# A gated transformer block on eight cores: every engine's order, and the load order, written anew

## The chip, the cores and the metric

The kernel runs on the 8 cores of one Trainium2 chip, each with its own engines: TensorE (PE in the profile, its weight loads PEld), VectorE (DVE), ScalarE (ACT), GpSimd (POOL) and the DMA-issuing SyncE (SP). A core works on 4 of the 32 batches and never speaks to another core. The metric is the device time of the slowest core, in microseconds (us); lower is better.

## The reference

`x` is (32, 256, 512), the context `ctx` is (32, 256, 512). Block rounding gives each run of 32 numbers along the contracted dimension a power-of-two step from its largest magnitude and rounds to multiples of it.

```
n = layernorm(x)
h = gelu_tanh(einsum('eth,efh->etf', n, ctx))       # scores of each batch
x = x + tanh(g_xattn) * einsum('etf,efh->eth', h, ctx)
n = layernorm(x)
h = gelu(block_round(n) @ block_round(w_fc).T + b_fc)      # 512 -> 2048
x = x + tanh(g_ffn) * (block_round(h) @ block_round(w_proj).T + b_proj)   # 2048 -> 512
```

## The kernel before

There is no scheduler. Each engine has one function in which the calls stand in the order in which that engine runs them, and semaphores tie the engines together. An instruction waits at the head of its engine's queue, with all that is behind it. What the change rewrites is these five written orders (the one of GpSimd is left as it is).

A core's 4 batches are 8 token tiles of 128 tokens (`m` 0 to 7), two per batch `b`. The steps, with the engine that runs each:

- **Attention part, per batch.** VectorE takes the statistics of x (`stats1`), GpSimd finishes them, VectorE (tiles 0 to 3) or ScalarE's `norm1` (tiles 4 to 7) normalizes. TensorE transposes (`turn("xn", m)`) and ScalarE copies the result out (`copy`). TensorE computes `scores(b)` in 16 matmuls, ScalarE applies `gelu1(b)`, TensorE multiplies by the context in `mix(m)`, and VectorE adds the result to x (`residual1(m)`) and takes new statistics (`stats2(b)`). `mix(m)` waits until `residual1(m-2)` has freed its bank.
- **Rounding of x and of w_fc.** ScalarE's `norm2(b)` writes x2n, VectorE finds block maxima (`round_x`). ScalarE takes magnitudes of w_fc (`magnitudes_fc(c)`, five loads `c`), VectorE reduces them (`magic_fc(c)`). TensorE's `turn("xq", m)` and `turn("fc", n)` transpose and round at once by adding and taking away a large number, and `copy` puts them in xqT and fcT. Turns use four PSUM banks in a ring that the list TURNS describes, two turns to one copy; batch 3 of x is rounded on VectorE (`round_x16`) and transposed by DMA.
- **Rounding of w_proj.** `magnitudes_proj(c)` on ScalarE, then `proj_scales`, `proj_int`, `proj_rounded` on VectorE, in two halves; the first multiplication by w_proj waits for both `proj_rounded`.
- **Feed-forward part**, in two token groups `g` of 4 tiles. `fc(g, t)` (TensorE, 4 matmuls, `t` 0 to 15) is followed by `gelu(g, t)` (ScalarE) and the magnitudes of the hidden values (`magnitudes_four(g, c)` for four `t`, `magnitudes(g, n)` for two), which VectorE reduces in `hidden_max(g, 0..3)` and `hidden_scales(g)`. `round_hidden(g, n)` rounds a piece of the hidden values on VectorE (2 instructions), `project(g, n)` and `finish(m)` on TensorE multiply it by w_proj. The last piece of group 0 is rounded by three DMAs that GpSimd issues (`add_magic`, `take_magic`).
- **End.** Tiles 0 to 3 are scaled by ScalarE and added to the output by DMA. Tiles 4 to 7 are finished by `residual2(m)` on VectorE, after `finish(m)`, and each is stored by SyncE with one DMA of 256 KB.

SyncE starts with 27 loads in a fixed order (`load_x`, `load_cols` and `load_rows` for the two layouts of the context, `load_fc`, `load_proj`, the biases).

Of the kernel before, what the change touches and what calls it, by code (L numbers as in the profile page):

```python
# [51 lines left out]
TURNS = [("xn", 0, 1), ("xn", 1, 1), ("xn", 2, 2), ("xn", 4, 2), ("fc", 0, 2), ("fc", 2, 2), ("xn", 6, 2),  # L52
         ("xq", 0, 2), ("fc", 4, 2), ("xq", 2, 2), ("fc", 6, 2), ("fc", 8, 2), ("fc", 10, 2), ("fc", 12, 2),
# [13 lines left out]
def gated_block(nc, x_dram, cols_dram, rows_dram, g_xattn, g_ffn, fc_dram, b_fc, proj_dram, b_proj, out_dram):  # L67
    place = {}

    with ExitStack() as stack:  # L70
# [146 lines left out]
        def _(sp):  # L217
            def load_x(m):
                sp.dma_start(x[:, m, :], x_dram[m // MB, :, m % MB, :]).then_inc(x_in[m], 16)

            def load_cols(b):
                sp.dma_start(cols[:, b], cols_dram[b]).then_inc(cols_in[b], 16)

            def load_rows(b):
                sp.dma_start(rows[:, b], rows_dram[b]).then_inc(rows_in[b], 16)

            def load_fc(c):
                t, end = FC_LOADS[c]
# [8 lines left out]
            def load_fc_bias():  # L237
                sp.dma_start(fc_bias[:], b_fc).then_inc(fc_bias_in, 16)
# [24 lines left out]
            load_fc(2)  # L263
# [112 lines left out]
        def _(pe):  # L376
# [143 lines left out]
            mix(0)  # L520
            turn("xn", 2)
            turn("xn", 3)
            mix(1)
# [15 lines left out]
            turn("fc", 5)  # L539
            turn("xq", 2)  # L540
            turn("xq", 3)
            scores(3)
            turn("fc", 6)
            turn("fc", 7)
            fc(0, 0)
            fc(0, 1)
            mix(4)
# [23 lines left out]
            turn("xq", 4)
            turn("xq", 5)
            for n in range(0, 15):
                fc(1, n)
            project(0, 0)
            fc(1, 15)
# [18 lines left out]
        def _(act):  # L595
# [106 lines left out]
            gelu1(1)  # L702
            norm2(0)
            copy("xn", 4)
            magnitudes_fc(1)
            norm1(3)
            copy("fc", 0)
            magnitudes_fc(2)
            copy("fc", 2)
            copy("xn", 6)  # L710
            norm2(1)
            magnitudes_proj(0)
            copy("xq", 0)
            magnitudes_proj(1)
            copy("fc", 4)
            gelu1(2)
# [29 lines left out]
            copy("fc", 14)  # L746
# [24 lines left out]
        def _(dve):  # L771
# [352 lines left out]
```

## Time and profile before

| | |
|---|---|
| median of 3 runs | 126.69 us (126.11 to 126.95) |
| the profiled execution itself | 126.27 us |
| span of its slowest core (5), first to last instruction | 124.1 us |
| spans of the eight cores | 121.9 to 124.1 us |
| busy share in core 5: TensorE, VectorE, ScalarE, GpSimd | 92%, 83%, 66%, 18% |
| instructions in core 5 | 1644 |

All durations below are from the profiled execution, mostly of core 5. Between its span and its own time lie 2.2 us, and it stands 0.4 us below the median. The rows give the start of a run of like instructions and the time they were busy; since matmuls are pipelined and neighbours overlap by some tens of nanoseconds, the distance between two starts is the better price of a step.

### The profile page before, as it was taken

What the parts mean: (1) busy time and instruction counts of PE and PEld (TensorE: products, weight loads), DVE (VectorE), ACT (ScalarE), POOL (GpSimd) and SP (SyncE); (2) the same over time, 40 slices, a digit from 0 to 9 for tenths busy, and PEclk for the clock granted to TensorE, in tenths of its full rate; (3) what the DMA queues carried; (4) which work ended last, traced back from release to release, by engine and by line L of the source; (5) the groups of instructions that cost most, each with busy time, mean ns of one, the idle gap of its engine ahead of it and who ended that gap; (6) DMA issues with size and microseconds to landing.
All of it is one profiled execution on the core that took longest, in us unless ns stands there. A gap on an engine that the chain in (4) does not pass through costs nothing.

```text
span 124.1 us, 1644 instructions; the slowest of 8 cores (121.9 to 124.1 us)
## 1 busy us (share of the span) xinstructions
PE 114.7 (92%) x576; PEld 68.1 (55%) x576; DVE 102.5 (83%) x170; ACT 81.6 (66%) x95; POOL 22.7 (18%) x48
## 2 busy tenths in 40 slices
PE   4999999999999999999999975999999799999960
PEld 4989757666877864446636533444444244444420
DVE  1534458839984999999999999999999999999980
ACT  4421228699979999999999998689999105300000
POOL 2222042330300000052810000091042000460000
PEclk9999999999999999999999999999999999999999
DMA  2989999999999998200079016649929990099533
GB/s 66 269 236 304 316 297 311 357 325 333 338 315 319 337 359 277 75 3 0 0 141 195 7 23 183 217 80 194 203 41 137 184 181 3 2 116 155 149 114 143
DMA packets 8972, 22.65 MB, mean 183 GB/s; under 512 B 1924, under 2 KB 2436, under 8 KB 8068
## 3 DMA queue, kind: packets, MB, share of 16 engines
q1 hardware_dynamic: 6128, 17.31, 43.0%
q0 software_dynamic: 2832, 5.24, 26.4%
q8 instruction: 4, 0.07, 0.2%
q14 instruction: 4, 0.03, 0.1%
q10 hardware_dynamic: 4, 0.00, 0.0%
HBM read 14.95 MB, written 3.15 MB: 146 GB/s over the span
## 4 chain that ended last, share of the span: by engine, by line
DVE 59%; PE 23%; issue 8%; ACT 3%; DMA 3%; POOL 1%; POOLq 0%
DVE hq L991 13%; PE ps_h L419 9%; DVE projT L925 6%; DVE hq L999 5%; DVE projT L887 4%; PE ps_t L391 4%; PE ps_o L437 4%; DVE habs L944 3%; DVE xmax L816 3%; DVE fcT L864 3%; DVE hmax L947 3%; DMA x<-x_dram 3%; DVE x L1011 2%; DVE x L789 2%; PE ps_t L405 2%
## 5 line engine op out<-in xcount | busy, mean ns | idle before, releaser
L457 PE MATMUL ps_h<-xqT,fcT 128*128 128x512 bf16 x96 | 22.9, 379 | 2.2 <-ACT xqT L608 1.2
L457 PEld LDWEIGHTS ps_h<-xqT,fcT 128*128 128x128 bf16 x96 | 9.1, 98 | 15.0 <-issue 2.0
L642 ACT ACTIVATE hid<-ps_h,fc_bias 128x512 f32<-128x512 f32 x24 | 15.9, 688 | 1.7 <-PE ps_h L457 1.7
L991 DVE TENSOR_TENSOR hq<-hid,hinv 128x1024 int16<-128x1024 f32 (+3 forms) x13 | 16.9, 1300 | 0.0
L419 PE MATMUL ps_h<-norm,ctx 128*128 128x256 f32 x64 | 14.7, 383 | 0.2 <-ACT norm L608 0.2
L473 PE MATMUL ps_t<-projT,hq 128*128 128x512 bf16 x64 | 14.6, 379 | 0.0
L419 PEld LDWEIGHTS ps_h<-norm,ctx 128*128 128x128 f32 x64 | 12.0, 192 | 2.7 <-ACT norm L608 1.1
L437 PE MATMUL ps_o<-ctx,act 128*128 128x512 f32 x28 | 13.1, 596 | 0.0
L669 ACT ACTIVATE habs<-hid 128x2048 bf16<-128x2048 bf16 x6 | 11.5, 1909 | 0.2
L864 DVE TENSOR_TENSOR fcT<-fcT 128x512 bf16<-128x512 bf16 (+5 forms) x25 | 8.1, 323 | 3.3 <-ACT fcT L675 2.6
L473 PEld LDWEIGHTS ps_t<-projT,hq 128*128 128x128 bf16 x64 | 6.3, 98 | 7.5
L775 DVE BATCH_NORM_STATS2 bn<-x 128x6 f32<-128x512 f32 x8 | 5.2, 688 | 6.1 <-DMA x<-x_dram 6.0
L405 PEld LDWEIGHTS ps_t<-eye,fc_raw 128*128 128x128 f32 x64 | 8.0, 141 | 3.7 <-issue 1.0
L999 DVE TENSOR_TENSOR hq<-hq,hstep 128x1024 bf16<-128x1024 int16 (+3 forms) x13 | 9.5, 733 | 0.4
L405 PE MATMUL ps_t<-eye,fc_raw 128*128 128x128 f32 x64 | 9.6, 273 | 0.0
L503 PE MATMUL ps_o<-magic 128*128 128x128 bf16 x58 | 7.0, 313 | 1.8 <-DVE magic L1016 1.8
L473 PE MATMUL ps_o<-projT,hq 128*128 128x512 bf16 x32 | 7.6, 379 | 0.7 <-DVE hq L999 0.7
L608 ACT CAST fcT<-ps_t 128x1024 bf16<-128x1024 f32 x8 | 8.0, 1003 | 0.0
L608 ACT COPY norm<-ps_t 128x1024 f32<-128x1024 f32 (+1 forms) x5 | 4.2, 839 | 5.8 <-PE ps_t L391 5.8
L675 ACT ACTIVATE fcT<-fc_raw 128x2048 bf16<-128x2048 bf16 (+1 forms) x5 | 7.9, 1575 | 0.0
L437 PEld LDWEIGHTS ps_o<-ctx,act 128*128 128x128 f32 x28 | 5.2, 190 | 4.8 <-issue 4.3
L816 DVE TENSOR_REDUCE xmax<-x2n 128x32 f32<-128x1024 f32 x4 | 7.6, 1893 | 0.2 <-issue 0.2
(98 smaller groups left out, 193.7 us busy)
## 6 DMA issues: line engine op xcount, KB each, us to landing
fc_raw<-w_fc_dram SPq DMA_DIRECT2D x3, 1024.0 KB, 24.0
x<-x_dram SPq DMA_DIRECT2D x8, 256.0 KB, 9.1
ctx<-cols_dram SPq DMA_DIRECT2D x4, 512.0 KB, 14.7
ctx<-rows_dram SPq DMA_DIRECT2D x4, 512.0 KB, 19.0
proj_front<-w_proj_dram SPq DMA_DIRECT2D x2, 1024.0 KB, 21.9
proj_tail<-w_proj_dram SPq DMA_DIRECT2D x2, 1024.0 KB, 27.3
x<-y_bias POOLq DMA_DIRECT2D x2, 1024.0 KB, 9.6
out_dram<-x SPq DMA_DIRECT2D x8, 256.0 KB, 2.8
```

Of the source, the lines that this page charges most:

```text
L405: pe.matmul(whole[:, k, :], src[:, k * P:(k + 1) * P], eye[:], is_transpose=True, start=(k == 0), stop=False)
L419: mm = pe.matmul(scores_bank(b, c), cols[:, b, k, c * P:(c + 1) * P], xnT[:, b % RING, k, :], start=(k == 0), stop=(k == KT - 1))
L437: mm = pe.matmul(ps_o[:, m % MIX_RING, :], act1[:, b, c, m % MB * P:(m % MB + 1) * P], rows[:, b, c, :], start=(c == 0), stop=(c == FT - 1))
L457: mm = pe.matmul(hidden_bank(g, t), fcT[:, k, t * P:(t + 1) * P], xqT[:, k, TOK * g:TOK * (g + 1)], start=(k == 0), stop=(k == KT - 1))
L473: mm = pe.matmul(result_bank(GT * g + m), hq[g][:, t, m * P:(m + 1) * P], projT[:, t, :], start=(t == 0), stop=(t == HT - 1))
L608: nc.scalar.copy(dst.rearrange("p k (c n) -> p c k n", c=count), ps_t[:, bank:bank + count]).then_inc(copied, 1)
L642: nc.scalar.activation(hid[g][:, t, :], hidden_bank(g, t), ACT.Gelu, bias=fc_bias[:, t:t + 1]).then_inc(gelu_done, 1)
L669: nc.scalar.activation(habs[g][:, n % RING], upper(hid[g][:, HC * c:HC * (c + 1), :]), ACT.Abs).then_inc(habs_ready, 2)
L816: nc.vector.tensor_reduce(xmax[:].rearrange("p (m q) -> p m q", m=MB), src.rearrange("p m i q -> p m q i"), AX_X, ALU.max, apply_absolute_ ...
L864: nc.vector.tensor_tensor(low, low, high, ALU.max).then_inc(fcmax_done, 1)
L991: nc.vector.tensor_tensor(hq[g][:, at, tok].bitcast(I16), hid[g][:, at, tok], hinv[:, tok].unsqueeze(1).broadcast_to([P, end - t, tok.stop ...
L999: nc.vector.tensor_tensor(hq[g][:, at, tok], hq[g][:, at, tok].bitcast(I16), hstep[:, tok].unsqueeze(1).broadcast_to([P, end - t, tok.stop ...
```

## The change

The same instructions are issued on every engine, with the same shapes and waits; only their order differs, in five places: the list TURNS, and the written orders of SyncE, TensorE, ScalarE and VectorE. No function is added. The core of the diff:

```diff
-TURNS = [("xn", 0, 1), ("xn", 1, 1), ("xn", 2, 2), ("xn", 4, 2), ("fc", 0, 2), ("fc", 2, 2), ("xn", 6, 2),
-         ("xq", 0, 2), ("fc", 4, 2), ("xq", 2, 2), ("fc", 6, 2), ...
+TURNS = [("xn", 0, 1), ("xn", 1, 1), ("xn", 2, 2), ("xn", 4, 2), ("fc", 0, 2), ("xn", 6, 2), ("fc", 2, 2),
+         ("xq", 0, 2), ("xq", 2, 2), ("fc", 4, 2), ("fc", 6, 2), ...
@@ SyncE
+            load_x(2)
             load_x(3)
-            load_x(2)
...
+            load_x(7)
             load_cols(1)
             load_fc(0)
             load_rows(1)
-            load_x(7)
             load_x(6)
             load_fc(1)
-            load_fc(2)
+            load_fc_bias()
             load_cols(2)
             load_proj(0)
             load_proj(1)
             load_cols(3)
+            load_fc(2)
+            load_rows(2)
             load_fc(3)
...
@@ TensorE
             mix_first()
-            mix(0)
             turn("xn", 2)
             turn("xn", 3)
+            mix(0)
             mix(1)
             scores(1)
             turn("xn", 4)
             turn("xn", 5)
             mix(2)
+            mix(3)
             turn("fc", 0)
             turn("fc", 1)
-            mix(3)
-            turn("fc", 2)
-            turn("fc", 3)
             turn("xn", 6)
             turn("xn", 7)
             scores(2)
+            turn("fc", 2)
+            turn("fc", 3)
             turn("xq", 0)
             turn("xq", 1)
-            turn("fc", 4)
-            turn("fc", 5)
+            scores(3)
             turn("xq", 2)
             turn("xq", 3)
-            scores(3)
...
@@ VectorE
             hidden_scales(0)
             hidden_magic()
-            proj_int(3)
+            round_hidden(0, 0)
+            hidden_max(1, 0)
+            round_hidden(0, 1)
             proj_rounded(1)
-            hidden_max(1, 0)
-            round_hidden(0, 0)
-            round_hidden(0, 1)
...
```

**ScalarE, the middle of the program.** `act<-ps_h` is gelu1(3), `hid` a gelu of group 0, `projT` a magnitudes_proj, `fcT<-fc_raw` a magnitudes_fc, `habs` a magnitudes_four, and the CASTs are copies. Before, from magnitudes_fc(3) and gelu1(3) on, 12 rows:

```order
L675 ACTIVATE fcT<-fc_raw 128x4x4x128 [waits fc_in3]
L624 ACTIVATE act<-ps_h 128x512 [waits s_ready]
L647 ACT_TABLE_LOAD
L647 ACTIVATE spare<-power 128x1 [waits spare_done]
L608 CAST fcT<-ps_t 128x2x4x128 [waits turned]
L642 ACTIVATE hid_49<-ps_h,fc_bias 128x512 [waits h_ready,fc_bias_in]
L642 ACTIVATE hid_49<-ps_h,fc_bias 128x512 [waits h_ready]
L681 ACTIVATE projT<-proj_tail 128x16x128 [waits proj_in2]
L675 ACTIVATE fcT<-fc_raw 128x4x4x128 [waits fc_in4]
L642 ACTIVATE hid_49<-ps_h,fc_bias 128x512 [waits h_ready] x2
L669 ACTIVATE habs_53<-hid_49 128x2048 [waits gelu_done,o_ready]
L681 ACTIVATE projT<-proj_tail 128x16x128 [waits proj_in3]
```

ScalarE at the same place now, from the table load behind gelu1(3) on:

```order
L642 ACT_TABLE_LOAD
L642 ACTIVATE spare<-power 128x1 [waits spare_done]
L603 CAST xqT<-ps_t 128x2x4x128 [waits turned]
L670 ACTIVATE fcT<-fc_raw 128x4x4x128 [waits fc_in3]
L637 ACTIVATE hid_49<-ps_h,fc_bias 128x512 [waits h_ready,fc_bias_in]
L637 ACTIVATE hid_49<-ps_h,fc_bias 128x512 [waits h_ready]
L676 ACTIVATE projT<-proj_tail 128x16x128 [waits proj_in2]
L637 ACTIVATE hid_49<-ps_h,fc_bias 128x512 [waits h_ready] x2
L664 ACTIVATE habs_53<-hid_49 128x2048 [waits gelu_done,o_ready]
L670 ACTIVATE fcT<-fc_raw 128x4x4x128 [waits fc_in4]
L603 CAST fcT<-ps_t 128x2x4x128 [waits turned]
L676 ACTIVATE projT<-proj_tail 128x16x128 [waits proj_in3]
```

Behind gelu1(3) now stand a copy into xqT, magnitudes_fc(3), and (behind magnitudes_fc(4)) the copy of turns fc 4 and 5; the row behind the last one is the copy of fc 6 and 7, which before was the one behind the table load.

**TensorE, from the end of a w_fc turn over scores(2).** `norm` rows of L391 are the turns xn 6 and 7, L419 is scores(2). Before, with the end of turn fc 3 in front:

```order
L406 MATMUL ps_t<-magic,fcexp 128x512
L407 MATMUL ps_t<-minus,fcexp 128x512
L391 MATMUL ps_t<-eye,norm 128x128 [waits xn_scalar,copied]
L391 MATMUL ps_t<-eye,norm 128x128 x3
L391 MATMUL ps_t<-eye,norm 128x128 [waits xn_scalar,copied]
L391 MATMUL ps_t<-eye,norm 128x128 x3
L419 MATMUL ps_h<-norm,ctx 128x256 [waits act1_ready,cols_in2,copied]
L419 MATMUL ps_h<-norm,ctx 128x256 x7
L405 MATMUL ps_t<-eye,x2n 128x128 [waits minus_ready,xexp_done,copied]
L405 MATMUL ps_t<-eye,x2n 128x128 x3
```

TensorE at the same place now, with the end of turn fc 1 in front:

```order
L406 MATMUL ps_t<-magic,fcexp 128x512
L407 MATMUL ps_t<-minus,fcexp 128x512
L391 MATMUL ps_t<-eye,norm 128x128 [waits xn_scalar,copied]
L391 MATMUL ps_t<-eye,norm 128x128 x3
L391 MATMUL ps_t<-eye,norm 128x128 [waits xn_scalar,copied]
L391 MATMUL ps_t<-eye,norm 128x128 x3
L419 MATMUL ps_h<-norm,ctx 128x256 [waits act1_ready,cols_in2,copied]
L419 MATMUL ps_h<-norm,ctx 128x256 x7
L405 MATMUL ps_t<-eye,fc_raw 128x128 [waits fcexp_done,copied]
L405 MATMUL ps_t<-eye,fc_raw 128x128 x3
```

Turns xn 6 and 7 now follow the turns fc 0 and 1, and the turns fc 2 and 3 stand behind scores(2), where the turns xq 0 and 1 were. In the same way the turns fc 4 and 5 and xq 2 and 3, ahead of scores(3) before, are behind it now.

**VectorE, the end of the program.** `x<-ps_h` and `x<-ps_t` with three inputs are residual2(4) to (7), L991 and L999 (L984 and L992 now) the two halves of a round_hidden(1, n). Before:

```order
L991 TENSOR_TENSOR hq_52<-hid_50,hinv 128x4x256 [waits hinv_done]
L999 TENSOR_TENSOR hq_52<-hq_52,hstep 128x4x256 [waits hint_done]
L1011 SCALAR_TENSOR_TENSOR x<-ps_h,gate,x 128x512 [waits bias_added1,y_ready]
L991 TENSOR_TENSOR hq_52<-hid_50,hinv 128x4x128 [waits hinv_done]
L999 TENSOR_TENSOR hq_52<-hq_52,hstep 128x4x128 [waits hint_done]
L991 TENSOR_TENSOR hq_52<-hid_50,hinv 128x2x128 [waits hinv_done]
L999 TENSOR_TENSOR hq_52<-hq_52,hstep 128x2x128 [waits hint_done]
L991 TENSOR_TENSOR hq_52<-hid_50,hinv 128x2x128 [waits hinv_done]
L999 TENSOR_TENSOR hq_52<-hq_52,hstep 128x2x128 [waits hint_done]
L1011 SCALAR_TENSOR_TENSOR x<-ps_h,gate,x 128x512 [waits y_ready]
L1011 SCALAR_TENSOR_TENSOR x<-ps_t,gate,x 128x512 [waits y_ready] x2
```

VectorE at the same place now:

```order
L992 TENSOR_TENSOR hq_52<-hq_52,hstep 128x4x256 [waits hint_done]
L1004 SCALAR_TENSOR_TENSOR x<-ps_h,gate,x 128x512 [waits bias_added1,y_ready]
L984 TENSOR_TENSOR hq_52<-hid_50,hinv 128x4x256 [waits hinv_done]
L992 TENSOR_TENSOR hq_52<-hq_52,hstep 128x4x256 [waits hint_done]
L1004 SCALAR_TENSOR_TENSOR x<-ps_h,gate,x 128x512 [waits y_ready]
L984 TENSOR_TENSOR hq_52<-hid_50,hinv 128x4x128 [waits hinv_done]
L992 TENSOR_TENSOR hq_52<-hq_52,hstep 128x4x128 [waits hint_done]
L984 TENSOR_TENSOR hq_52<-hid_50,hinv 128x2x128 [waits hinv_done]
L992 TENSOR_TENSOR hq_52<-hq_52,hstep 128x2x128 [waits hint_done]
L984 TENSOR_TENSOR hq_52<-hid_50,hinv 128x2x128 [waits hinv_done]
L992 TENSOR_TENSOR hq_52<-hq_52,hstep 128x2x128 [waits hint_done]
L1004 SCALAR_TENSOR_TENSOR x<-ps_t,gate,x 128x512 [waits y_ready] x2
```

residual2(4) has moved ahead of round_hidden(1, 6), and residual2(5) from behind all rounding to behind that one.

## Rows read from the trace of the kernel before

**Rows 1.** The page, busy time of each engine (us, share of span, instructions).

```profile
PE 114.7 (92%) x576; PEld 68.1 (55%) x576; DVE 102.5 (83%) x170; ACT 81.6 (66%) x95; POOL 22.7 (18%) x48
```

**Rows 2.** Windows: stretch, its length, busy us per engine, granted clock, DMA share, GB/s.

```profile
18.97:43.44 24.47, 24.47 (x133) 19.01 (x134) 19.09 (x45) 22.14 (x23) 3.90 (x12) 1.00 0.99 331
43.44:76.22 32.78, 31.59 (x153) 16.96 (x151) 31.82 (x51) 32.17 (x38) 5.51 (x10) 1.00 0.42 108
```

**Rows 3.** Timeline of TensorE: start us, busy us, line, operation [idle before, releaser].

```profile
16.83 1.04 PE L391 MATMUL ps_t<-eye,norm 128*128 128x128 f32 x8
...
18.97 3.72 PE L419 MATMUL ps_h<-norm,ctx 128*128 128x256 f32 x16 [0.24 <-ACT norm L608]
...
39.98 3.62 PE L419 MATMUL ps_h<-norm,ctx 128*128 128x256 f32 x16
...
43.44 0.60 PE L405 MATMUL ps_t<-eye,fc_raw 128*128 128x128 f32 x4
...
45.17 1.89 PE L457 MATMUL ps_h<-xqT,fcT 128*128 128x512 bf16 x8
...
72.39 1.90 PE L457 MATMUL ps_h<-xqT,fcT 128*128 128x512 bf16 x8 [0.87 <-ACT fcT L608]
...
77.27 1.90 PE L457 MATMUL ps_h<-xqT,fcT 128*128 128x512 bf16 x8 [1.24 <-ACT xqT L608]
...
98.83 1.90 PE L473 MATMUL ps_o<-projT,hq 128*128 128x512 bf16 x8 [0.67 <-DVE hq L999]
```

**Rows 4.** Timeline of ScalarE, the same columns.

```profile
41.70 1.94 ACT L675 ACTIVATE fcT<-fc_raw 128x2048 bf16<-128x2048 bf16 x1
...
43.70 0.60 ACT L624 ACTIVATE act<-ps_h 128x512 f32<-128x512 f32 x1
...
44.31 1.28 ACT L647 ACT_TABLE_LOAD   x1
...
45.72 0.99 ACT L608 CAST fcT<-ps_t 128x1024 bf16<-128x1024 f32 x1
...
46.61 1.27 ACT L642 ACTIVATE hid<-ps_h,fc_bias 128x512 f32<-128x512 f32 x2
...
52.26 0.69 ACT L642 ACTIVATE hid<-ps_h,fc_bias 128x512 f32<-128x512 f32 x1 [0.18 <-PE ps_h L457]
...
76.22 0.99 ACT L608 CAST xqT<-ps_t 128x1024 bf16<-128x1024 f32 x1
```

**Rows 5.** DMA issue of the fourth w_fc load: its start, then microseconds to landing.

```profile
15.29 0.74 SPq L229 DMA_DIRECT2D fc_raw<-w_fc_dram  x1
...
fc_raw<-w_fc_dram SPq DMA_DIRECT2D x1, 1024.0 KB, 24.0
```

**Rows 6.** Timeline of VectorE around the first rounding of the hidden values.

```profile
76.34 0.69 DVE L944 TENSOR_TENSOR habs<-habs 128x1024 bf16<-128x1024 bf16 x1
...
80.23 2.28 DVE L925 TENSOR_TENSOR projT<-proj_tail,pinv 128x2048 int16<-128x2048 f32 x1
...
82.55 2.58 DVE L931 TENSOR_TENSOR projT<-projT,pstep 128x4096 bf16<-128x4096 int16 x1
...
85.05 0.68 DVE L942 TENSOR_TENSOR hmax<-habs 128x1024 bf16<-128x1024 bf16 x1
...
85.66 2.28 DVE L991 TENSOR_TENSOR hq<-hid,hinv 128x2048 int16<-128x2048 f32 x1
...
89.11 2.29 DVE L991 TENSOR_TENSOR hq<-hid,hinv 128x2048 int16<-128x2048 f32 x1
```

**Rows 7.** Timeline of VectorE, its last two instructions.

```profile
119.09 1.42 DVE L1011 SCALAR_TENSOR_TENSOR x<-ps_t,gate,x 128x512 f32<-128x512 f32 x2
```

**Rows 8.** Last stores, us to landing: first and last two of core 5, last two of core 0.

```profile
out_dram<-x SPq DMA_DIRECT2D x1, 256.0 KB, 2.0
...
out_dram<-x SPq DMA_DIRECT2D x2, 256.0 KB, 2.6
...
out_dram<-x SPq DMA_DIRECT2D x2, 256.0 KB, 3.0
```

More of the change, by code:

```diff
@@ L572, in _ @@
             turn("xq", 5)
-            for n in range(0, 15):
+            for n in range(0, 16):
                 fc(1, n)
             project(0, 0)
-            fc(1, 15)
             project(0, 1)
@@ L702, in _ @@
             gelu1(1)
+            copy("xn", 4)
             norm2(0)
-            copy("xn", 4)
             magnitudes_fc(1)
@@ L707, in _ @@
             copy("fc", 0)
-            magnitudes_fc(2)
[L709 to L716, printed above, removed]
+            copy("xn", 6)
+            magnitudes_proj(0)
+            norm2(1)
+            magnitudes_proj(1)
+            gelu1(2)
+            copy("fc", 2)
+            copy("xq", 0)
+            magnitudes_fc(2)
+            gelu1(3)
+            load_gelu()
             copy("xq", 2)
             magnitudes_fc(3)
-            gelu1(3)
-            load_gelu()
-            copy("fc", 6)
             gelu(0, 0)
@@ L728, in _ @@
             magnitudes_four(0, 0)
+            magnitudes_fc(4)
+            copy("fc", 4)
             magnitudes_proj(3)
+            copy("fc", 6)
+            gelu(0, 4)
             norm2(2)
-            gelu(0, 4)
             gelu(0, 5)
@@ L737, in _ @@
             copy("fc", 10)
+            magnitudes_four(0, 1)
             gelu(0, 8)
-            magnitudes_four(0, 1)
+            copy("fc", 12)
             gelu(0, 9)
+            copy("fc", 14)
             gelu(0, 10)
-            copy("fc", 12)
             gelu(0, 11)
@@ L752, in _ @@
             copy("xq", 4)
-            for n in range(0, 5):
+            for n in range(0, 4):
                 gelu(1, n)
             magnitudes_four(1, 0)
-            for n in range(5, 12):
+            for n in range(4, 12):
                 gelu(1, n)
             magnitudes_four(1, 1)
-            gelu(1, 12)
             magnitudes_four(1, 2)
-            gelu(1, 13)
-            gelu(1, 14)
+            for n in range(12, 16):
+                gelu(1, n)
             magnitudes(1, 6)
-            gelu(1, 15)
             magnitudes(1, 7)
@@ L1039, in _ @@
             proj_int(0)
-            magic_fc(3)
             proj_int(1)
+            magic_fc(2)
             residual1(4)
+            proj_rounded(0)
             residual1(5)
             stats2(2)
-            magic_fc(4)
+            magic_fc(3)
+            hidden_max(0, 0)
             residual1(6)
@@ L1048, in _ @@
             stats2(3)
-            hidden_max(0, 0)
+            magic_fc(4)
+            proj_scales(1)
             round_x(2)
-            proj_scales(1)
+            round_x(3)
+            hidden_max(0, 1)
             proj_int(2)
-            hidden_max(0, 1)
-            round_x(3)
-            proj_rounded(0)
             hidden_max(0, 2)
+            proj_int(3)
             hidden_max(0, 3)
@@ L1059, in _ @@
             hidden_magic()
-            proj_int(3)
+            round_hidden(0, 0)
+            hidden_max(1, 0)
+            round_hidden(0, 1)
             proj_rounded(1)
-            hidden_max(1, 0)
-            round_hidden(0, 0)
-            round_hidden(0, 1)
             hidden_max(1, 1)
+            round_hidden(0, 2)
             hidden_max(1, 2)
-            round_hidden(0, 2)
             hidden_max(1, 3)
             hidden_scales(1)
-            for n in range(0, 7):
+            for n in range(0, 6):
                 round_hidden(1, n)
             residual2(4)
+            round_hidden(1, 6)
+            residual2(5)
             round_hidden(1, 7)
```

30 lines of the change are left out of this document (11 added, 19 removed).

## The prediction

> **What bounds the kernel now.** I read the busy shares first [rows 1]: TensorE 92%, VectorE 83%, ScalarE 66%. By them TensorE is the bound and ScalarE has room. The shares are means over stages, so next come two windows [rows 2]. From 19 to 43 us TensorE has no idle time (24.47 of 24.47 us), and the DMA queues are full at 331 GB/s. From 43 to 76 us ScalarE is busy for 32.17 of 32.78 us, more than TensorE with 31.59. The third view is the timeline: there TensorE waits three times after 19 us, twice for a copy of ScalarE (0.87 us at 72.4, 1.24 us at 77.3) and once for VectorE (0.67 us at 98.8) [rows 3]. So three engines hand the end from one to the next: TensorE, then ScalarE up to the copy of xq 4 and 5 that frees fc(1, 0), then TensorE again in fc(1, .) and the multiplications by w_proj. VectorE runs beside them with hardly a pause, and has its say only where its slack is used up. The sum below goes by this chain: start of scores(1), start of scores(3), that copy, fc(1, 0), last matmul, last store.
>
> **Step 1, TensorE up to scores(3): it comes 2.6 us sooner.** Turns xn 2 and 3 now stand ahead of mix(0). Two turns take 0.87 us (1.04 busy less the 0.17 by which the last matmul trails), a mix of batch 0 as long, so the copy behind the turns starts 0.86 us sooner. It held scores(1) back until 18.97; now TensorE's own queue does, free at 16.83 + 0.87 + 0.86 = 18.56: -0.41 us [rows 3]. From there to scores(3) it took 39.98 - 18.97 = 21.01 us, and nothing waited. In the new order fc 4 and 5 and xq 2 and 3 stand behind scores(3); a pair of such turns costs 45.17 - 43.44 = 1.73 us, so 3.46 us leave the stretch. One gap enters: scores(2) now comes directly behind the turns xn 6 and 7 and must wait for their copy. From the start of such turns to the scores that need them it took 18.97 - 16.83 = 2.14 us with mix(1) for cover; the turns themselves take 0.87, so 1.27 us are idle. scores(3) then starts at 18.56 + 21.01 - 3.46 + 1.27 = 37.38. gelu1(3) follows the start of scores(3) by 43.70 - 39.98 = 3.72 us [rows 3, 4]: 41.10 us, against 43.70.
>
> **Step 2, ScalarE up to the copy of xq 4 and 5: it comes 1.4 us later.** From gelu1(3) to that copy it took 76.22 - 43.70 = 32.52 us [rows 4]. Every item of it stays. Three join, which ran before gelu1(3) until now: the copy of xq 2 and 3, the copy of fc 4 and 5 (0.89 us each, 46.61 - 45.72) and magnitudes_fc(3). The last stood 2.00 us before gelu1(3); its own pitch, by the 1.94 us it is busy and the 0.1 us by which neighbours overlap (0.99 busy against 0.89), is 1.84. Together 3.6 us, at 41.10 + 32.52 + 3.6 = 77.2. Waits come on top, since TensorE and ScalarE now run nearly level here: I walked both queues with these pitches, and found gelu(0, 3) at 0.15, the copy of fc 14 and 15 at 0.3 and gelu(0, 11) at 0.2 us behind their matmuls, less what gaps there were, in all 0.4. The copy starts at 77.6. From it to fc(1, 0) it is 77.27 - 76.22 = 1.05 us: fc(1, 0) at 78.65, 1.4 us later than now. The bounds of this term are TensorE's own work below, and one wait per handover above; both are rivals.
>
> **Step 3, TensorE to its last matmul: 0.84 us come back.** The gap at 98.83 (0.67 us in the row, 0.84 counted from the start-to-start pitch of 0.216 us per matmul) was a wait for round_hidden(0, 2), and with TensorE later it closes, if VectorE is on time. So the last matmul comes 1.4 - 0.84 = 0.55 us later.
>
> **What VectorE must cover.** It waits for the last magnitudes of group 0, which end about when the copy starts, 77.7. hidden_max(0, 3), hidden_scales(0) and hidden_magic take 80.23 - 76.34 = 3.9 us less the head of hidden_max(0, 3), already in it; one rounding is 89.11 - 85.66 = 3.45, a hidden_max(1, 0) 0.61, a proj_rounded 85.05 - 82.55 = 2.5 [rows 6]. The change moves proj_rounded(1) behind two roundings: 77.7 + 3.9 + 3.45 + 0.61 + 3.45 + 2.5 = 91.6. project(0, 0) waits for it and is due at 78.65 + 64 x 0.216 = 92.5. So the move costs nothing with 0.9 us to spare; before, that operand lay ready 5.2 us ahead (85.05 against a start at 90.2). proj_int(3), 2.2 us, now runs ahead of the last hidden_max, beside ScalarE's late stretch. Further back, mix(6) waits for residual1(4), now behind magnitude work in VectorE's queue: by my walk it is ready 2 us ahead.
>
> **The loads.** fc 2 moves behind four others. In the place it takes, the fourth w_fc load landed at 15.29 + 24.0 = 39.3 us [rows 5]; with 1 MB less ahead of it (3.2 us at 331 GB/s) about 36.2. magnitudes_fc(2) wants it at 38.4, and ScalarE has 0.8 us of slack behind that before gelu1(3). Even if the place decides and not the bytes, 39.3 costs 0.1 us. The swap of x 2 and 3 helps VectorE by less than one bn_stats, in a stretch where TensorE is still behind; x 7 taken ahead delays cols 1 by 0.25 MB or 0.8 us; it had landed by 18.97 at the latest, so this costs between nothing and 1.2 us, and I take nothing.
>
> **The residuals and the last stores.** Before, three residual2 ran together at the end, and stores 5, 6 and 7 went out within 1.4 us [rows 7]. Now residual2(4) and (5) go out while TensorE still has 3 us and more of work; VectorE then ends its rounding about 1.3 us ahead of the last finish, and the last instruction is bound by finish(7) both ways. The gain is in the store: the first store, alone, landed in 2.0 us, the last two on this core in 2.6 (median), on core 0 in 3.0 [rows 8]. With one store fewer in the pack I take 0.5 us off, between 0 and 1.0. The Trainium skill ("DMA: Bandwidth & Descriptors", Anatomy of one DMA) puts the fixed part of a DMA at about 2.0 us whatever else goes on. By that the neighbours cost nothing and the spread would give 0, for 127.2 us in the end; the rows above, with 2.0 alone and up to 3.0 in a pack, speak against it.
>
> **Sum.** +1.4 - 0.84 - 0.5 = +0.06 us on the profiled execution's 126.27, whose 2.2 us outside the 124.1 of the span I leave as they are. That execution is 0.42 us under the median of the runs, so I predict 126.7 us for the median, no change. A measurement of this kernel can tell about 1% from no change, 1.27 us.
>
> **Rivals.**
> - *ScalarE doesn't bind.* If its pitches shrink where it isn't waited for, TensorE alone sets fc(1, 0). From scores(3) it took 77.27 - 39.98 = 37.29 us; 3.46 us are added, the 0.87 us wait goes: 37.38 + 39.88 = 77.26, as before. Then 0.84 and 0.5 come off whole: -1.35, 125.3 us. For it: ScalarE's share over the span is just 66% [rows 1]. Against: the window says 98% busy [rows 2].
> - *Lockstep, slower.* Between gelu1(3) and the copy of xq 4 and 5 ScalarE takes up eight results that by my walk come less than 0.3 us before it is free. If TensorE is a little late to each, each costs a wait as at 52.26, 0.18 us [rows 4]: 8 x 0.18 = 1.44 us more. It decides from the point at which TensorE is 0.3 us late, and gives 128.1 us.
> - *VectorE becomes the bound.* proj_rounded(1) has 0.9 us to spare. If VectorE is 1.5 us late there, TensorE waits 0.6 us: 127.3 us. For it: VectorE is full in this stretch. Against: its late work starts from the same ScalarE row as TensorE's, so both shift together.
>
> **How the numbers follow.** The forecast, with its own range of 125.7 to 127.6, has 0.60; ScalarE not binding 0.22, lockstep 0.11, VectorE 0.07. The range to hold 8 in 10 takes in the first two cases: 125.2 to 127.8. Faster by over 1% needs less than 125.4: 0.23, nearly all of it the first rival. Slower by over 1% needs more than 128.0: 0.10. Between: 0.67.
>
> **What would show it.** In the profile after: scores(1) 0.4 us sooner relative to mix_first, an idle gap of 1.2 to 1.3 us before scores(2), gelu1(3) near 41.1, a wait for ScalarE at fc(0, 14) of over 1 us, fc(1, 0) near 78.6 (all on a core that starts as this one did), no wait at project(0, 2), and a last store that lands under 2.6 us. A fc(1, 0) at or before 77.3 makes me wrong on the fast side; a TensorE wait at project(0, 0) shows VectorE.

## The result: 0.8 us faster, and the profile after

The changed kernel took 125.22 us (median of 20 runs; 124.49 to 126.25 but for one) where the kernel before took 126.03 us beside it. The ratio is 0.9945, with a 95% interval of 0.992 to 0.9969. That is under the 1% of 1.27 us, but it is not nothing, and the forecast of no change missed it; 125.22 lies at the lower edge of the range (125.2 to 127.8). The profiled execution took 126.25 us, its cores 121.5 to 123.5 us, the slowest core 0.

Some executions, on some chips most, had a pair or a die of the cores at a granted clock near 0.83; from here on kernels are compared by the mean span of the cores whose clock was above 0.95, with a 95% interval (a core counts once for each execution, so "34 cores" are 34 such spans). By that measure the changed kernel has 122.10 ± 0.10 us in these 20 runs. The cores of the kernel before were recorded beside the experiments, on other chips: 122.84 ± 0.16, 122.89 ± 0.19 and 123.03 ± 0.29 us on three of them, where the changed kernel, run on the first and the third, has 122.17 and 122.09. So the gain is 0.7 us on one chip and 0.9 on the other.

Page of the changed kernel, core 0, the busy line and the chain, against [rows 1]: the shares are nearly the same, and a fifth of the chain is now loads of w_fc.

```profile
PE 112.6 (91%) x569; PEld 65.9 (53%) x576; DVE 102.7 (83%) x170; ACT 81.8 (66%) x95; POOL 24.1 (20%) x48
...
PE 54%; DMA 19%; SPq 11%; ACT 9%; issue 3%; DVE 1%; ACTq 0%
```

Core 0 is a core with late loads, so the steps are read first on core 3 (span 122.4 us, no wait for a load). TensorE there, against [rows 3]; the columns are those of [rows 3]:

```profile
18.24 3.62 PE L419 MATMUL ps_h<-norm,ctx 128*128 128x256 f32 x16
...
27.88 1.04 PE L391 MATMUL ps_t<-eye,norm 128*128 128x128 f32 x8
28.75 3.62 PE L419 MATMUL ps_h<-norm,ctx 128*128 128x256 f32 x16
...
35.68 3.62 PE L419 MATMUL ps_h<-norm,ctx 128*128 128x256 f32 x16
...
72.15 1.89 PE L457 MATMUL ps_h<-xqT,fcT 128*128 128x512 bf16 x8 [1.53 <-ACT hid L637]
...
76.93 1.90 PE L457 MATMUL ps_h<-xqT,fcT 128*128 128x512 bf16 x8 [1.16 <-ACT xqT L603]
...
91.02 1.89 PE L473 MATMUL ps_o<-projT,hq 128*128 128x512 bf16 x8
...
97.92 1.89 PE L473 MATMUL ps_o<-projT,hq 128*128 128x512 bf16 x8
```

The second and third rows decide the case: the turns xn 6 and 7 start at 27.88, and scores(2) follows at 28.75, which is their own length of 0.87 us: no wait shows. The waits at fc(0, 14) and at fc(1, 0) are where the prediction wanted them (1.53 and 1.16 us), and project(0, 2) at 97.92 waits for nothing.

ScalarE on core 3, against [rows 4]: gelu1(3), the table load, the copy that now follows it, and the copy of xq 4 and 5.

```profile
39.40 0.60 ACT L619 ACTIVATE act<-ps_h 128x512 f32<-128x512 f32 x1 [0.27 <-PE ps_h L419]
40.01 1.28 ACT L642 ACT_TABLE_LOAD   x1
...
41.41 0.99 ACT L603 CAST xqT<-ps_t 128x1024 bf16<-128x1024 f32 x1
...
75.88 0.99 ACT L603 CAST xqT<-ps_t 128x1024 bf16<-128x1024 f32 x1
```

Cores 0, 1, 2 and 4 differ from it in one thing, late loads that they don't make up for (cores 5, 6 and 7 have waits of 0.2 to 1.2 us too, and swallow them). ScalarE on core 0, columns as above, has three waits for DMA, where no core of the kernel before had one in the two windows of [rows 2]:

```profile
24.93 1.06 ACT L670 ACTIVATE fcT<-fc_raw 128x1024 bf16<-128x1024 bf16 x1 [0.85 <-DMA fc_raw<-w_fc_dram]
...
30.89 1.91 ACT L676 ACTIVATE projT<-proj_front 128x2048 bf16<-128x2048 bf16 x1 [1.67 <-DMA proj_front<-w_proj_dram]
...
38.68 1.91 ACT L670 ACTIVATE fcT<-fc_raw 128x2048 bf16<-128x2048 bf16 x1 [0.38 <-DMA fc_raw<-w_fc_dram]
...
40.50 0.58 ACT L619 ACTIVATE act<-ps_h 128x512 f32<-128x512 f32 x1
```

On core 1 it is the first load of w_fc:

```profile
20.06 1.06 ACT L670 ACTIVATE fcT<-fc_raw 128x1024 bf16<-128x1024 bf16 x1 [1.80 <-DMA fc_raw<-w_fc_dram]
```

Such waits hold the copies behind them. On core 0 TensorE waits in turn, at fc(0, 0):

```profile
43.77 1.67 PE L457 MATMUL ps_h<-xqT,fcT 128*128 128x512 bf16 x7 [1.10 <-ACT xqT L603]
```

Windows of core 0 over scores(1) to fc(0, 0) and on to the copy of xq 4 and 5, against [rows 2], same columns. In the first the queues stay full (share 1.00) and TensorE loses 1.6 us of 26.73; in the second ScalarE is busy for 32.45 of 33.09 us.

```profile
17.04:43.77 26.73, 25.12 (x124) 18.21 (x126) 20.74 (x43) 22.25 (x25) 4.86 (x15) 1.00 1.00 326
43.77:76.86 33.09, 31.28 (x157) 17.47 (x158) 31.92 (x56) 32.45 (x36) 6.83 (x10) 1.00 0.52 138
```

VectorE on core 3, its last rounding and residuals, against [rows 6, 7]:

```profile
80.82 2.29 DVE L984 TENSOR_TENSOR hq<-hid,hinv 128x2048 int16<-128x2048 f32 x1
...
88.63 2.29 DVE L924 TENSOR_TENSOR projT<-projT,pstep 128x4096 bf16<-128x4096 int16 x1
...
111.79 0.74 DVE L1004 SCALAR_TENSOR_TENSOR x<-ps_h,gate,x 128x512 f32<-128x512 f32 x1
...
114.31 0.75 DVE L1004 SCALAR_TENSOR_TENSOR x<-ps_h,gate,x 128x512 f32<-128x512 f32 x1
...
117.98 1.61 DVE L1004 SCALAR_TENSOR_TENSOR x<-ps_t,gate,x 128x512 f32<-128x512 f32 x2 [0.55 <-PE ps_t L473]
```

The same chain, cut into the stretches of the prediction and measured from start to start (us). "Quiet" is the mean of cores 3, 5, 6 and 7; the column before is core 5's, and the others agree with it to 0.1 but for the first and the last row.

| stretch | before | forecast | after, quiet | after, core 0 |
|---|---|---|---|---|
| scores(0) to scores(1) | 8.27 | 7.86 | 7.87 | 8.35 |
| scores(1) to scores(3) | 21.01 | 18.82 | 17.46 | 18.49 |
| scores(3) to gelu1(3) | 3.72 | 3.72 | 3.76 | 4.97 |
| gelu1(3) to the copy of xq 4, 5 | 32.52 | 36.5 | 36.48 | 36.36 |
| that copy to fc(1, 0) | 1.05 | 1.05 | 1.05 | 1.05 |
| fc(1, 0) to VectorE's end | 43.25 | 42.4 | 42.65 | 42.66 |
| VectorE's end to the span's | 3.6 (mean 3.8) | 3.1 | 3.05 | 2.93 |
| sum | 113.4 | 113.5 | 112.3 | 114.8 |

On cores 0 and 6 the record of the first matmul of fc(1, 0) is missing; its start is taken one matmul (0.216 us) ahead of the second.

### The profile page after: what moved, and what is told of

The parts are those of the page before. It is cut to its first block, busy times and chain, and to the rows that moved or that the text cites. A ratio compares the mean times of both kernels' runs of the same rounds, so it can differ in the third digit from the quotient of the medians.

```text
span 123.5 us, 1637 instructions; the slowest of 8 cores (121.5 to 123.5 us)
## 1 busy us (share of the span) xinstructions
PE 112.6 (91%) x569; PEld 65.9 (53%) x576; DVE 102.7 (83%) x170; ACT 81.8 (66%) x95; POOL 24.1 (20%) x48
## 4 chain that ended last, share of the span: by engine, by line
PE 54%; DMA 19%; SPq 11%; ACT 9%; issue 3%; DVE 1%; ACTq 0%
DMA fc_raw<-w_fc_dram 19%; PE ps_h L457 14%; PE ps_t L473 11%; PE ps_o L473 6%; PE ps_t L457 6%; PE ps_h L473 6%; PE ps_t L405 4%; PE ps_o L437 4%; SPq L219 4%; ACT hid L637 2%; SPq L222 2%; PE ps_t L407 2%; PE ps_t L406 2%; SPq L232 2%; ACT habs L653 2%
## 5 line engine op out<-in xcount | busy, mean ns | idle before, releaser
L457 PE MATMUL ps_h<-xqT,fcT 128*128 128x512 bf16 x91 | 21.8, 379 | 4.2 <-ACT xqT L603 2.5
L984 DVE TENSOR_TENSOR hq<-hid,hinv 128x1024 int16<-128x1024 f32 (+3 forms) x13 | 16.9, 1300 | 0.0
L419 PE MATMUL ps_h<-norm,ctx 128*128 128x256 f32 x64 | 14.7, 383 | 1.0 <-issue 0.8
L419 PEld LDWEIGHTS ps_h<-norm,ctx 128*128 128x128 f32 x64 | 11.8, 190 | 3.8 <-ACT norm L603 1.5
L992 DVE TENSOR_TENSOR hq<-hq,hstep 128x1024 bf16<-128x1024 int16 (+3 forms) x13 | 9.8, 755 | 0.4
L457 PE MATMUL ps_t<-xqT,fcT 128*128 128x512 bf16 x32 | 7.6, 379 | 0.0
L306 POOL TENSOR_SCALAR rstd<-mv 128x2 f32<-128x2 f32 x4 | 1.5, 386 | 30.3 <-DVE mv L792 30.3
## 6 DMA issues: line engine op xcount, KB each, us to landing
proj_tail<-w_proj_dram SPq DMA_DIRECT2D x2, 1024.0 KB, 29.9
```

What stands on the lines that cost most here:

```text
L419: mm = pe.matmul(scores_bank(b, c), cols[:, b, k, c * P:(c + 1) * P], xnT[:, b % RING, k, :], start=(k == 0), stop=(k == KT - 1))
L457: mm = pe.matmul(hidden_bank(g, t), fcT[:, k, t * P:(t + 1) * P], xqT[:, k, TOK * g:TOK * (g + 1)], start=(k == 0), stop=(k == KT - 1))
L984: nc.vector.tensor_tensor(hq[g][:, at, tok].bitcast(I16), hid[g][:, at, tok], hinv[:, tok].unsqueeze(1).broadcast_to([P, end - t, tok.stop ...
L992: nc.vector.tensor_tensor(hq[g][:, at, tok], hq[g][:, at, tok].bitcast(I16), hstep[:, tok].unsqueeze(1).broadcast_to([P, end - t, tok.stop ...
```

## The experiments

Theory A is that the forecast's gap before scores(2) doesn't exist, which is worth 1.3 us. The rivals put the 0.8 us elsewhere: in the load order, in the last residuals, or in ScalarE not binding. Five kernels take the change apart; the rest try to do better with what they showed.

**The changed kernel again**, as the base on the chip of the next three experiments.

> The changed kernel as it is, for the comparisons on this chip. Expected by every theory: 0.4 to 1.0 us under the kernel before, as already measured (ratio 0.9945).

122.17 ± 0.22 us (34 cores), the kernel before 122.84 ± 0.16: -0.7 us. In its profiled execution the last stretch, from VectorE's end, takes 3.4 us in the mean of the eight cores (2.9 to 3.9), not 3.05.

**The wait that the prediction charged**, put in by hand: scores(2) waits for the copy of turns xn 6 and 7.

```diff
-                pe.wait_ge(copied, TURN["xn", MB * (b + 1) - 1] + 1)
+                pe.wait_ge(copied, TURN["xn", 7 if b == 2 else MB * (b + 1) - 1] + 1)
```

> The changed kernel with one wait more: scores(2) waits for the copy of turns xn 6 and 7, as the prediction wrongly supposed it does (it needs only xn 4 and 5). Theory A (this supposed wait is what failed in step 1, the rest of the chain was sized right): scores(2) starts 1.2 to 1.3 us later after scores(1), 11.8 us instead of 10.5, gelu1(3) and fc(1, 0) move by as much, and the time is 1.0 to 1.3 us above the changed kernel, that is 0.3 to 0.6 us above the kernel before. Theory B (ScalarE has slack that swallows it, and the gain came from the stores): less than 0.4 us above the changed kernel.

122.99 ± 0.58 us (8 cores), 0.8 ± 0.6 us above the changed kernel; so few cores at full clock are too few to tell 1.2 us from 0.4, and the profile has to decide. TensorE of core 2, turns xn 6 and 7, scores(2), scores(3):

```profile
27.89 1.04 PE L391 MATMUL ps_t<-eye,norm 128*128 128x128 f32 x8
...
30.06 3.72 PE L419 MATMUL ps_h<-norm,ctx 128*128 128x256 f32 x16 [1.14 <-ACT norm L603]
...
37.09 3.62 PE L419 MATMUL ps_h<-norm,ctx 128*128 128x256 f32 x16
```

The gap is there now: 1.14 us in the row, 1.30 from start to start (30.06 - 27.89 against 0.87), scores(1) to scores(3) is 18.84 us where the prediction had 18.82, and from scores(1) to fc(1, 0) it takes 60.1 us on both cores of the profile at full clock, 1.4 us more than on quiet cores of the changed kernel. So the size was right, and the wait itself was what the kernel doesn't have.

**The load order of before** in the changed kernel.

```diff
-            load_x(2)
             load_x(3)
+            load_x(2)
...
-            load_x(7)
...
+            load_x(7)
             load_x(6)
             load_fc(1)
-            load_fc_bias()
+            load_fc(2)
...
-            load_fc(2)
-            load_rows(2)
             load_fc(3)
+            load_rows(2)
+            load_fc_bias()
             load_proj(2)
-            load_rows(3)
             load_fc(4)
+            load_rows(3)
```

> The changed kernel with the order of loads of the kernel before. Theory A (the new load order puts loads behind ScalarE's need on some cores, 0.5 to 1.9 us of waits there on six of eight): those waits go, the spread of the cores shrinks, and the slowest core is 0.3 to 1.0 us faster than in the changed kernel. Theory B (the new loads cost nothing, as predicted, or help through x 7): within 0.2 us, or slower because rows of the context or w_proj now come late.

123.38 ± 0.27 us (36 cores): 1.2 us slower than the changed kernel and 0.5 us slower than the kernel before. ScalarE's wait on core 3, the largest; all six cores at full clock wait for the two first loads of w_proj, 0.8 to 2.5 us in all:

```profile
31.42 1.91 ACT L676 ACTIVATE projT<-proj_front 128x2048 bf16<-128x2048 bf16 x1 [2.47 <-DMA proj_front<-w_proj_dram]
```

The expectation was wrong here. ScalarE's new order takes the first load of w_proj at 29.9 us on a quiet core; before it was taken at 34.1. The new load order takes 1 MB of w_fc out from ahead of it, and that is what lets it land in time on most cores. One wait did go, as expected: with x 7 back behind them, none of the six cores waits for the first load of w_fc any more. Loads and ScalarE's order are one edit, and neither should be costed alone.

**The old places of residual2(4) and (5)** in the changed kernel, twice, on two chips.

```diff
-            for n in range(0, 6):
+            for n in range(0, 7):
                 round_hidden(1, n)
             residual2(4)
-            round_hidden(1, 6)
-            residual2(5)
...
+            residual2(5)
```

> The changed kernel with residual2(4) and (5) where they were: (4) behind round_hidden(1, 6), (5) behind all rounding. Theory A (spreading them pays through the last store alone): VectorE ends 0 to 0.3 us later, the time from the end of VectorE's last instruction to the end of the span grows from about 3.0 to 3.8 us, the total is 0.5 to 1.0 us above the changed kernel. Theory B (the pack of stores costs nothing, only fixed completion counts): within 0.2 us.

> The changed kernel with the old places of residual2(4) and (5) once more, since in the first runs the cores of one die or both were disturbed. By the undisturbed die of those (VectorE's end 42.7 us after fc(1, 0) as in the changed kernel, 2.8 to 3.1 us from there to the end) Theory B now leads: within 0.2 us of the changed kernel. Theory A (the pack of stores costs when all eight cores store at once): 0.3 to 0.8 us above it.

122.01 ± 0.19 and 121.96 ± 0.19 us (40 cores each), the first level with the 122.17 of the changed kernel on the same chip. VectorE of core 3 in the second shows why, residual2(4), (5), then (6) and (7):

```profile
112.84 0.74 DVE L1004 SCALAR_TENSOR_TENSOR x<-ps_h,gate,x 128x512 f32<-128x512 f32 x1
...
115.88 0.75 DVE L1004 SCALAR_TENSOR_TENSOR x<-ps_h,gate,x 128x512 f32<-128x512 f32 x1
117.20 1.61 DVE L1004 SCALAR_TENSOR_TENSOR x<-ps_t,gate,x 128x512 f32<-128x512 f32 x2 [0.58 <-PE ps_t L473]
```

In the kernel before the last three ran back to back because VectorE was late with its rounding ([rows 7] has the last two; residual2(5) starts at 118.43). In the changed kernel it is early (it idles 0.58 us before the last pair), so the stores are apart wherever residual2(5) stands.

**The new places alone**, in the kernel before (the same diff with its signs turned).

> The kernel before with the new place of residual2(4) and (5) alone. Here VectorE has no time to spare at the end, so residual2(5) ahead of the last roundings pushes round_hidden(1, 9) from 118.5 to about 119.2 us on the clock of the profile before, and finish(7) by 0 to 0.3 us. Theory A (a pack of three stores delays the last one): from VectorE's end to the end of the span falls from a mean of 3.8 to 3.0 to 3.4 us in undisturbed runs, net -0.2 to -0.6 us. Theory B (the stores cost the same packed or not): that stretch stays, net 0 to +0.3 us.

123.04 ± 0.20 us (48 cores) beside 122.89 ± 0.19 on the same chip; the ratio of whole executions is 0.9998 (0.9922 to 1.0073). In the profiled execution VectorE ends 0.1 us later after fc(1, 0) and the rest of the span falls to 2.8 to 3.6 us on its four cores at full clock, as theory A had it, but the time doesn't move. So the residuals are not the gain, in either kernel; why the shorter stretch of that one execution isn't seen in the mean is open.

**Turns xn 2 and 3 ahead of mix(0), alone**, in the kernel before.

```diff
             mix_first()
-            mix(0)
             turn("xn", 2)
             turn("xn", 3)
+            mix(0)
```

> The kernel before with turns xn 2 and 3 ahead of mix(0) alone. Step 1 of the prediction, first part: from scores(0) to scores(1) 7.86 instead of 8.27 us and nothing else changes in the chain (58.3 us to fc(1, 0), 43.25 us to VectorE's end), so -0.4 us. Rival: ScalarE's norm1(2) waits for GpSimd anyway and passes the wait on, 0 us.

122.40 ± 0.21 us (48 cores): -0.5 ± 0.3 us, and scores(0) to scores(1) takes 7.85 us on its quiet cores. This first part of step 1 was right (0.4 us by the chain), and by itself it is about half of the 0.8 us.

**Lighter ScalarE late in group 0.** gelu(0, 12) ahead of magnitudes_four(0, 2), the copy of xq 4 and 5 ahead of magnitudes(0, 7), and proj_rounded(1) ahead of round_hidden(0, 1).

```diff
             gelu(0, 11)
-            magnitudes_four(0, 2)
             gelu(0, 12)
+            magnitudes_four(0, 2)
             gelu(0, 13)
...
-            magnitudes(0, 7)
             copy("xq", 4)
+            magnitudes(0, 7)
```

> The changed kernel with ScalarE's stage shortened where TensorE waits for it: gelu(0, 12) ahead of magnitudes_four(0, 2), the copy of xq 4 and 5 ahead of magnitudes(0, 7), and on VectorE proj_rounded(1) ahead of round_hidden(0, 1). Theory A (ScalarE's queue sets fc(1, 0), step 2): from gelu1(3) to that copy 35.5 instead of 36.5 us, fc(1, 0) 1.0 us sooner, and since VectorE then becomes the bound at the end about 0.5 us under the changed kernel. Rival (VectorE is as tight already at project(0, 0) and at the last roundings): the 1.0 us sooner is lost there and the time is within 0.2 us of the changed kernel.

122.82 ± 0.13 us (52 cores), level with the kernel before on this chip and 0.9 us slower than the changed kernel with the old tail there (121.96). TensorE on core 3:

```profile
72.45 1.02 PE L457 MATMUL ps_h<-xqT,fcT 128*128 128x512 bf16 x4 [1.35 <-ACT hid L637]
...
76.32 1.90 PE L457 MATMUL ps_h<-xqT,fcT 128*128 128x512 bf16 x8 [1.10 <-ACT xqT L603]
```

The wait only moved from fc(0, 14) to fc(0, 15), which needs the bank that gelu(0, 13) frees, and the copy came 0.07 us sooner. VectorE, which wants the magnitudes that were put back, waits, and with no pause behind that it ends 42.9 us after fc(1, 0) instead of 42.65:

```profile
77.25 0.69 DVE L937 TENSOR_TENSOR habs<-habs 128x1024 bf16<-128x1024 bf16 x1 [0.83 <-ACT habs L653]
```

**Three more, on another chip** (the kernel before has 124.42 ± 0.13 us there): norm2(1) ahead of magnitudes_proj(0), so that the wait for w_proj has work ahead of it; both gelu(0, 12) and (0, 13) ahead of magnitudes_four(0, 2), with the other two edits above; and both together.

```diff
-            magnitudes_proj(0)
             norm2(1)
+            magnitudes_proj(0)
```

> The changed kernel with ScalarE's norm2(1) ahead of magnitudes_proj(0), which waits for a load on the cores whose loads are late. Theory A (on the slower cores ScalarE's waits for w_proj and w_fc loads are what the changed order pays): the wait for proj_front shrinks from up to 1.7 to at most 0.3 us, VectorE's wait before round_x(1) (1 to 3 us) shrinks too, cores without late loads are the same to 0.1 us, and the mean core is 0.1 to 0.3, the slowest 0.2 to 0.8 us under the changed kernel. Rival (ScalarE catches those waits up before gelu1(3)): within 0.1 us.

> The first try at a lighter ScalarE moved one gelu and found that fc(0, 15) then waits for gelu(0, 13) and the copy for its turn. Here gelu(0, 12) and (0, 13) both stand ahead of magnitudes_four(0, 2), the copy of xq 4 and 5 ahead of magnitudes(0, 7), proj_rounded(1) ahead of round_hidden(0, 1). Theory A (ScalarE's queue and this round trip set fc(1, 0)): from gelu1(3) to the copy 35.4 to 35.7 instead of 36.5 us, no wait of TensorE at fc(0, 14) or (0, 15), fc(1, 0) 0.8 to 1.0 us sooner, and 0.4 to 0.8 us of it kept at the end, where VectorE becomes the bound. Rival (VectorE takes it all): within 0.2 us of the changed kernel.

> Both of the edits before together. By theory A 0.6 to 1.2 us under the changed kernel, ratio to the kernel before about 0.986; by the rivals no more than 0.2 us under the changed kernel.

The changed kernel itself wasn't run on this chip, so these stand against the kernel before and against one another. The means are 123.33 ± 0.20 (norm2 first, ratio 0.9916, 0.9863 to 0.9969), 124.14 ± 0.23 (two gelus) and 123.82 ± 0.18 us (both; 0.9973, 0.9938 to 1.0009). With two gelus gelu1(3) to the copy falls from 36.48 to 35.74 us, 0.74 us as hoped, which shows that ScalarE did bind this stretch. It comes back at the end, and in two ways. On most cores fc(1, 0) to VectorE's end grows from 42.5 (norm2 first) to 42.9 us, the last pair of residual2 waits for nothing, and the last stores take 3.5 to 4.6 us after it: VectorE, which doesn't gain from an earlier fc(1, 0), is the bound. On one core of the two gelus and on four of both edits together that stretch is 43.3 to 44.2 us, and there it is TensorE: it now idles 1.95 us in one piece ahead of fc(1, 0) (in the changed kernel 1.16 there and 1.53 at fc(0, 14)), and then the granted clock falls to 0.50, its lower level of 1.2 GHz, for up to 3 us. Core 5 and then core 7 of both together, fc(1, 0) and (1, 1) with what follows; the second row of core 5 is its window from 77 to 78 us:

```profile
76.05 3.23 PE L457 MATMUL ps_h<-xqT,fcT 128*128 128x512 bf16 x8 [1.95 <-ACT xqT L603]
77.00:78.00 1.00, 1.00 (x4) 0.39 (x3) 0.97 (x2) 0.39 (x1) 0.00 (x0) 0.50 0.00 0
118.63 1.61 DVE L1004 SCALAR_TENSOR_TENSOR x<-ps_t,gate,x 128x512 f32<-128x512 f32 x2 [1.08 <-PE ps_t L473]
```

```profile
76.89 1.90 PE L457 MATMUL ps_h<-xqT,fcT 128*128 128x512 bf16 x8 [1.96 <-ACT xqT L603]
118.27 1.53 DVE L1004 SCALAR_TENSOR_TENSOR x<-ps_t,gate,x 128x512 f32<-128x512 f32 x2
```

The same eight matmuls take 3.23 us on core 5 and 1.90 on core 7, and on core 5 VectorE then waits for TensorE. Why the clock falls on some cores only is not known.

A fourth moves load_fc(1) ahead of load_x(6) and the w_fc bias behind load_cols(3), on top of both.

> As the one before, with the second w_fc load ahead of x 6 and the small bias load later. Theory A: the wait of ScalarE for the second w_fc load (0.9 us on the slowest core of the changed kernel) shrinks by up to 0.8 us on late cores, 0 to 0.4 us under the one before. Rival: x 6 lands up to 1.6 us later and holds up VectorE and norm1(3), 0 to 0.5 us above the one before.

124.14 ± 0.20 us, ratio 0.9975 (0.9927 to 1.0024): nothing gained over the 123.82.

**The best of them against the changed kernel in the same rounds.** norm2 first, the same with the old tail, and the changed kernel.

> The changed kernel itself, to have its time on the same chip and in the same rounds as the two below. Both theories: about 0.7 us (0.99 to 1.00 of the kernel before) under the kernel before; its stages as in the trace after: scores(1) to scores(3) 17.4 us where the granted clock stays at 1.0, gelu1(3) to the copy of xq 4 and 5 36.5 us, fc(1, 0) to the last VectorE instruction 42.65 us.

> The changed kernel with norm2(1) ahead of magnitudes_proj(0) only, against the changed kernel of the same rounds. Theory A: 0.3 to 0.5 us under it in the mean of the undisturbed cores, since no core's ScalarE waits for the first load of w_proj any more. Theory B: level to 0.2 us.

> The changed kernel with norm2(1) ahead of magnitudes_proj(0) and with the old places of residual2(4) and (5). Theory A (the wait of magnitudes_proj(0) for its load is paid on cores whose loads are late, and the place of the residuals is worth nothing): 0.3 to 0.5 us under the changed kernel of the same rounds, level with the next run to 0.2 us. Theory B (the wait is hidden later): level with the changed kernel to 0.2 us.

Changed kernel 122.09 ± 0.31 us (14 cores), norm2 first 121.74 ± 0.26 (22), with the old tail as well 121.97 ± 0.24 (26), before 123.03 ± 0.29 (38). On the cores at full clock in its profile the wait for w_proj is gone, and norm2 first is 0.35 us under the changed kernel; the intervals overlap, so this is the size that was expected, not a proof. The three can't be told apart from one another. Against the kernel before, norm2 first gains 1.1 us on one chip and 1.3 on the other.

## Why the prediction was wrong, point by point

- **Step 1, the step that failed.** "scores(2) now comes directly behind the turns xn 6 and 7 and must wait for their copy." scores(2) is computed from xn 4 and 5; xn 6 and 7 belong to scores(3). The wait in the code is for turn 2b + 1, the copy of which started at 22.8 us on core 3, 6 us ahead of scores(2). The order shows such a wait on the scores(2) row both before and after (the name `copied`), but a name doesn't say which count. The neighbour at 16.83 and 18.97 from which it was priced does need the turns right ahead of it. Put in by hand the gap cost 1.3 us; without it scores(1) to scores(3) is 17.46 us, against the 21.01 - 3.46 = 17.55 that the same working gives. The first part of the step (-0.41 us) was right: -0.40.
- **Step 2 held.** Three items at 3.6 and 0.4 us of waits made 36.5 us; it took 36.48. Since scores(3) came 1.36 us sooner than forecast, so did everything behind it, which gives fc(1, 0) level with before instead of 1.4 us later.
- **Step 3 held by 0.6 of 0.84 us.** project(0, 2) doesn't wait, but fc(1, 8) starts 0.1 us late and project(0, 0) 0.16 us late, the latter for proj_rounded(1), which runs from 88.63 to 90.92, with the multiplication at 91.02. The 0.9 us to spare were used up because hidden_max(0, 3) didn't begin with the copy, as reckoned, but 1.06 us after it (76.94 against 75.88): VectorE was still in the proj_int(3) ahead of it. The third rival is there at a quarter of its 0.6 us.
- **Loads: taken at nothing, wrong on four of eight cores.** Two terms are missing. The sum took the delay by x 7 at nothing and looked only at the context; the first load of w_fc stands behind it as well, and ScalarE waits up to 1.80 us for it (core 1), which it doesn't in the old load order. And ScalarE's earlier use of w_proj wasn't followed (1.67 us on core 0). On cores 0, 1, 2 and 4 scores(1) to fc(1, 0) took 60.9, 59.3, 58.9 and 59.9 us against 58.7 to 58.8 on the quiet ones. Mean cost 0.5 us, and on core 0, the slowest, 2.1.
- **Last stores: the size was near by luck, the reason wrong.** VectorE's end to the span's end fell from a mean of 3.8 to 3.05 us on the quiet cores (forecast 3.1; 3.4 in the repeat), but not by the place of residual2: with the old places it is 2.6 to 3.1. VectorE is earlier. The Trainium skill ("DMA: Bandwidth & Descriptors", Anatomy of one DMA) puts the fixed part of a DMA on GpSimd's path at about 2.0 us; the prediction applied that to stores that SyncE issues. The one that stood alone landed in 2.0 us [rows 8], but the last stretch went from 2.5 us (norm2 first) to 4.9 us (the last kernel with moved loads) over the cores compared, of which a fixed part can be the floor alone.
- **The sum.** -0.40 (step 1), 0.40 (scores(1) to fc(1, 0), 58.7 against 58.3), -0.60 (step 3) and -0.75 (stores) make -1.35 us on a quiet core. This is the number of the first rival, 125.3 us, by coincidence: ScalarE does bind, as step 2 said and as the kernels with two gelus show. The late loads give back 0.5 us in the mean of the cores, which leaves -0.85; measured were -0.81 by the medians, and by the cores -0.7 and -0.9 on two chips. The agreement is closer than the terms deserve, since the one for the stores was 0.3 us smaller in the repeat. Of the 1.5 us between 126.7 and 125.22 the other 0.7 are the base, since 20 runs put the kernel before at 126.03 and not at 126.69.

**Still open:** why the last stretch takes 2.8 us in one execution and 3.9 in another of the same kernel (core 3 of the changed kernel 2.81, and 3.91 in the repeat, both with the same gap before the last pair), and whether norm2 first is a gain over the changed kernel. VectorE's new order wasn't put back by itself in any run, so the 0.60 us of step 3, and VectorE's being early at the end, are read from traces and not shown by an experiment.

## What to carry to other kernels

When an order puts a consumer right behind a producer, look up which count it waits for before charging a gap; a name in a list of waits is not a dependency on the neighbour. Where one engine's order takes a loaded operand earlier, cost it together with the load order, on the core that starts worst. And when an engine binds up to one handover, ask who binds behind it: 0.74 us won on ScalarE bought nothing, since VectorE stood level, and where TensorE's pauses had been drawn together into one the clock fell on some cores as well.

## What the runs showed of the hardware

Cores with the same program and the same order of loads differ in when a load lands: in one execution with the old load order, the first load of w_proj let ScalarE go on at 29.60 us on core 6 and at 31.42 on core 3, each from its core's own start. The queues are full in this stretch (DMA share 1.00 in the first window of core 0 of the changed kernel). On the chip of norm2 first and the two gelus the granted clock fell in the middle of the attention part, though TensorE had been busy without a pause from 8 us on (in the first row here 2.00 of 2.00 us). Norm2 first on core 7 there, then the changed kernel on core 7 of its own chip (columns as in [rows 2]):

```profile
18.00:20.00 2.00, 2.00 (x10) 1.76 (x9) 1.20 (x5) 1.35 (x2) 0.77 (x3) 0.94 0.97 231
20.00:24.00 4.00, 4.00 (x15) 2.35 (x15) 3.21 (x11) 3.01 (x5) 1.31 (x4) 0.81 0.93 306
24.00:28.00 4.00, 4.00 (x19) 2.45 (x18) 2.65 (x7) 2.48 (x5) 0.52 (x3) 0.81 1.03 337
28.00:32.00 4.00, 4.00 (x23) 3.61 (x22) 3.69 (x9) 4.00 (x5) 1.42 (x4) 0.99 1.00 339
```

```profile
20.00:24.00 4.00, 4.00 (x19) 2.54 (x18) 2.89 (x11) 3.71 (x5) 1.02 (x3) 1.00 0.99 313
24.00:28.00 4.00, 4.00 (x26) 2.80 (x24) 3.30 (x9) 3.57 (x5) 1.54 (x6) 1.00 1.00 326
```

With the clock at 0.81 for most of it scores(1) to scores(2) took 11.95 us, at 1.00 10.51: 1.44 us more. This is why the times of that chip are set only against others of the same chip. The fall to 0.50 behind a 1.95 us pause, above, is another: there TensorE had been idle.
